# Moving the copy of the looked-back values from the sync engine's queue to ScalarE's

### What does this kernel compute?

```python
def look_around(t):                       # t: b, h, windows of 64, 64, 64
    p = jnp.pad(t, ((0, 0), (0, 0), (1, 0), (0, 0), (0, 0)))
    return jnp.concatenate([p[:, :, :w], p[:, :, 1:]], axis=3)
...
def _layer(x, wqkv, qs, ksc, wo, lg, lb, w1, b1, w2, b2):
    h = shift_token(x)                    # half of the features come from the token before
    q, k, v = jnp.split(h @ wqkv, 3, axis=-1)
    ...
    o = local_attention(q, k, v)          # 8 heads of 64, softmax(q k^T) v over 128 keys
    x = x + o @ wo
    h = shift_token(x)
    h = layer_norm(h) * lg + lb
    a, g = jnp.split(h @ w1 + b1, 2, axis=-1)
    return x + (a * gelu(g)) @ w2 + b2
```

### Which lines change?

`copy_values` goes from the sync program to the scalar program, unchanged in its waits and its two transfers. In the sync program it stood between `shift_in(b + 3)` and `shift_mid(b)`; in the scalar program it is the first thing of step b, ahead of `evac_T(b, 2)`.

```diff
@@ sync @@
-        def copy_values(v):
-            ring = v % 2
-            wait_bank(eng, emptied_of=[("v0", v), ("v1", v)], filled_by=[("PV3", v - 2)])
-            if v == 0:
-                eng.wait_ge(pool_set, CLEARS)
-            eng.dma_start(v_back[0:64, ring, :, :, :].rearrange("p t h d -> p (t h d)"),
-                          v_tok[0:64, ring, :, :, :].rearrange("p t h d -> p (t h d)")).then_inc(v_back_in[ring], 16)
-            eng.dma_start(v_back[64:128, ring, 1, :, :].rearrange("p h d -> p (h d)"),
-                          v_tok[64:128, ring, 0, :, :].rearrange("p h d -> p (h d)")).then_inc(v_back_in[ring], 16)
...
             if has(b + 3):
                 shift_in(b + 3)
-            if has(b + 1):
-                copy_values(b + 1)
             if has(b):
                 shift_mid(b)
@@ scalar @@
+        def copy_values(v):
...
         def step(b):
+            if has(b + 1):
+                copy_values(b + 1)
             if has(b):
                 evac_T(b, 2)
```

More of the change, by code:

```diff
@@ L1562, in evac_values @@
                            ACT.Copy).then_inc(empty(use), 1)
+        def copy_values(v):
+            ring = v % 2
+            wait_bank(eng, emptied_of=[("v0", v), ("v1", v)], filled_by=[("PV3", v - 2)])
+            if v == 0:
+                eng.wait_ge(pool_set, CLEARS)
+            eng.dma_start(v_back[0:64, ring, :, :, :].rearrange("p t h d -> p (t h d)"),
+                          v_tok[0:64, ring, :, :, :].rearrange("p t h d -> p (t h d)")).then_inc(v_back_in[ring], 16)
+            eng.dma_start(v_back[64:128, ring, 1, :, :].rearrange("p h d -> p (h d)"),
+                          v_tok[64:128, ring, 0, :, :].rearrange("p h d -> p (h d)")).then_inc(v_back_in[ring], 16)
         def roots(v):
```

### What did one profiled run look like?

One profiled execution on the slowest core, in us unless ns is written; L12 is line 12 of the kernel. 1 busy time (PEld: TensorE's weight loads), 2 busy tenths in 40 slices (PEclk: granted clock), 3 DMA queues, 4 the chain that ended last, 5 costly groups with the idle time before them and its releaser, 6 DMA issues.

```text
span 714.0 us, 18368 instructions
## 1 busy us (share of the span) xinstructions
PE 610.8 (86%) x6866; PEld 465.8 (65%) x6866; DVE 482.6 (68%) x966; ACT 486.3 (68%) x1016; POOL 322.7 (45%) x396
## 2 busy tenths in 40 slices
PE   3799999999999997748878989399999999998755
PEld 2567777666666664336766877377778777786645
DVE  2376787789888886265666587177777776876434
ACT  0267777778888886346646787278788777887532
POOL 4023455442133221376656574455565755564420
PEclk9999999999999999778988999699999999999967
DMA  3600000000002000031011111111110111111011
GB/s 104 164 2 2 2 1 3 2 2 2 2 1 66 12 1 1 12 103 32 2 45 32 27 40 41 28 31 39 38 39 14 34 33 39 38 32 32 10 37 30
DMA packets 36483, 21.01 MB, mean 29 GB/s; under 512 B 22522, under 2 KB 33580, under 8 KB 36396
## 3 DMA queue, kind: packets, MB, share of 16 engines
q1 hardware_dynamic: 35670, 19.51, 10.9%
q10 hardware_dynamic: 726, 0.33, 0.2%
HBM read 7.15 MB, written 1.05 MB: 11 GB/s over the span
## 4 chain that ended last, share of the span: by engine, by line
PE 30%; DMA 11%; SPq 5%; DVE 3%; issue 2%; POOL 1%; ACT 0%; DVEq 0%; POOLq 0%
DMA ffn_h1x<-x_all 7%; PE banks L1268 6%; PE banks L1372 5%; PE banks L1353 4%; PE banks L1409 3%; PE banks L1301 3%; PE banks L1340 3%; DMA ffn_hx<-x_all 3%; PE banks L1327 3%; SPq L1076 2%; SPq L1075 2%; SPq L1074 2%; PE banks L1317 1%; PE banks L1363 1%; DVE x_all L1733 1%
## 5 line engine op out<-in xcount | busy, mean ns | idle before, releaser
L650 DVE TENSOR_REDUCE attn_negmax<-banks 128x4 f32<-128x1024 f32 (+1 forms) x128 | 136.8, 1086 | 23.5 <-PE banks L397 18.9
L568 ACT ACTIVATE attn_probs<-banks 128x1024 f32<-128x1024 f32 (+1 forms) x128 | 117.4, 917 | 19.1 <-PE banks L386 15.2
L1268 PE MATMUL banks<-ffn_wqkvS,ffn_hT 128*128 128x512 f32 x288 | 88.0, 436 | 7.2 <-DVE ffn_by_sin L1683 4.0
L1524 ACT ACTIVATE ffn_probs<-banks,ffn_negmax 128x128 f32<-128x128 f32 x256 | 72.9, 371 | 19.6 <-DVE ffn_negmax L1701 19.5
L295 POOL TENSOR_SCALAR_AFFINE_SELECT attn_probs<-attn_probs 128x512 f32<-128x512 f32 x64 | 40.7, 635 | 93.8 <-ACT attn_probs L568 93.8
L284 POOL TENSOR_SCALAR x_all<-attn_y,attn_mv,attn_rstd 128x128 f32<-128x128 f32 x32 | 25.1, 793 | 105.7 <-ACT attn_rstd L586 92.9
L1213 POOL TENSOR_SCALAR ffn_hn_tok<-ffn_h1x,ffn_mv,ffn_rstd 128x128 f32<-128x128 f32 x32 | 25.7, 810 | 94.1 <-ACT ffn_rstd L1572 94.1
L1268 PEld LDWEIGHTS banks<-ffn_wqkvS,ffn_hT 128*128 128x128 f32 x288 | 54.4, 204 | 19.5 <-issue 5.5
L386 PE MATMUL banks<-attn_qm,attn_ks 32*128 32x256 f32 (+1 forms) x512 | 63.0, 323 | 4.6 <-ACT attn_probs L568 2.0
L442 PE MATMUL banks<-attn_probs,va 128*32 128x256 f32 (+1 forms) x1024 | 63.1, 365 | 3.4 <-issue 3.0
L375 PE MATMUL banks<-attn_ks,attn_qs 32*128 32x256 f32 (+1 forms) x512 | 63.2, 325 | 0.3 <-ACT attn_qs L538 0.3
(11 more groups left out here) (176 smaller groups left out, 1588.5 us busy)
## 6 DMA issues: line engine op xcount, KB each, us to landing
ffn_v_back<-ffn_v SPq DMA_DIRECT2D x16, 260.0 KB, 3.2
ffn_v_back<-ffn_v SPq DMA_DIRECT2D x16, 130.0 KB, 3.1
ffn_wqkv<-in_L_ffn_wqkv_dram SPq DMA_DIRECT2D x2, 768.0 KB, 5.6
ffn_hx<-x_all SPq DMA_DIRECT2D x16, 64.0 KB
x<-x_all SPq DMA_DIRECT2D x8, 128.0 KB
ffn_h1x<-x_all SPq DMA_DIRECT2D x16, 64.0 KB
out_dram<-x SPq DMA_DIRECT2D x4, 256.0 KB, 2.3
ffn_hx<-x_all SPq DMA_DIRECT2D x16, 63.5 KB
```

What stands on the lines that cost most here:

```text
L568: eng.activation(probs[:, u, :, :, q0:T], sh.banks[1][:, :].rearrange("p (b a q) -> p b a q", b=2, a=2)[:, :, :, q0:T], ACT.Exp, scale=SM_ ...
L650: eng.tensor_reduce(negmax[:, m % 2, t, 8 * gp:8 * gp + 8] .rearrange("p (a c b) -> p c b a", c=2, b=2)[:, jp, :, :], sh.banks[2 * (u % 2) ...
L1268: mm = eng.matmul(out, hT[:, v % 2, f, t * P:t * P + P], weights.wqkvS[v // B][:, e, column:column + INNER], start=(i == 0), stop=(i == 2))
L1524: ex = eng.activation(probs[:, g % 2, 2 * hb + ii, :], S[hb][:, ii * P:ii * P + P], ACT.Exp, bias=negmax[:, g % 2, hb, ii:ii + 1])
```

### How fast was the old version?

| what | value |
|---|---|
| median of 3 runs | 714.89 us (713.63 to 716.63) |
| profiled execution | 715.75 us, span 714.0 us, granted clock 0.944 |
| busy: TensorE, VectorE, ScalarE, GpSimd | 86%, 68%, 68%, 45% |
| value copies | 16 of 260.0 KB (3.2 us to landing), 16 of 130.0 KB (3.1 us) |

### Faster or slower?

New time over old: 1.0363, so slower.

The changed kernel takes 741.74 us (median of 4, 741.09 to 742.9) beside 715.76 us before on the same chip: ratio 1.0363, 95% interval 1.0324 to 1.0403, so 26 us slower. The profiled execution took 741.09 us, span 739.2 us, granted clock 0.939.

What follows compares the result with a forecast made beforehand. It took the steps, about 21 us each, to be tied by a loop through the residual: VectorE's add, the h1x transfer, VectorE's statistics. 714.9 plus 4.5 for delayed h1x gave 719.4; it predicted 719 us, between 711 and 730.

Steps and rivals of the forecast that it cites:

- the collision that was to cause it: At ScalarE's step start, 390 KB of values go out at the same moment as h1x, costing 4.5 us.
- if that delays h1x by half a microsecond: On the h1x flight of 5.3 us: the value copy beside it delays each by half a microsecond.
- in nine chained steps: In the two layers: about nine h1x flights on the chain, each delayed half a microsecond, cost 4.5 us.
- ScalarE's slack took its issues: At ScalarE's step head: 1.1 us lost to issues, covered by 1.79 us idle before 490.13, so counted as nothing.
- issues stall behind the sync engine's: ScalarE's issues stall behind the sync engine's 2.84 us issue: about 1.5 us a step, time 730; no separate chance.
- Taking the issues off the sync engine: Two issues, 0.52 and about 0.6 us, leave the sync engine; nothing on the chain waited for them, so no gain.
- hx land earlier: Copy no longer beside hx's tail, for which TensorE waited 6.3 us in four places: gain at most 2 to 3 us.

### Why was the prediction wrong?

**The direction held, and so did the collision that was to cause it; the cost did not.** The forecast was 719 us, between 711 and 730, because the values would go out at the same moment as h1x, the shifted residual that VectorE's statistics wait for. The kernel became slower through this, but by 26 us (715.76 to 741.74) and not by 4.5.

**The main cause is the copy's 390 KB on the DMA engines during the h1x flight.** With the kernel before left as it was, and two extra transfers at the head of ScalarE's step, the kernel took 717.0 us with 16 bytes in each row and 740.5 us with rows of the value copy's size. The bytes alone are worth 23.5 us, beside the 26 us of the change.

**First failed step: "if that delays h1x by half a microsecond".** The size had no row behind it. The flight grew from 5.34 us to between 6.75 and 7.34 us on the chain, 1.4 to 2.0 us more. The traces give a measure for it: the copies' queue was busy for 4.3% of the 16 engines' span after the change and for 0.3% with the tiny rows; 4.0% of 739.2 us in 16 copies is 1.85 us on every DMA engine per copy, by estimate. A transfer whose packets share an engine with the copy lost about that.

**Second failed step: "in nine chained steps".** A shift is three transfers, issued one after another by the sync engine, and nine was the number of h1x flights on the chain before. Two of these nine have no copy beside them, and in two more steps the chain ran through the third issue of h1x, so seven flights and two issues make nine colliding steps, which is luck. And the collision takes place in 13 steps: in the changed kernel all of them have h1x on the chain. In three of the four that were added, the chain had gone through hx, the shifted input of a later visit, which is issued behind h1x in the same queue. In the kernel before, hx was issued 1 us after the sync engine was free, so that was all the slack there was; now it waits for the third issue of h1x, which takes 4.3 us and not 2.8. Thirteen steps times 1.4 to 2.0 us of longer flight is 18 to 26 us, an upper figure for what the chain can lose by it, since the steps through hx had that slack.

**The granted clock adds to it.** Between the h1x issues at 523.80 and 609.11 us before it is 1.00, and in the stretch with the same work after, 535.02 to 628.96 us, it is 0.96. TensorE was without work for 5.5 us of the first and for 10.2 us of the second. The h1x flight that lands at 543.9 us shows how this goes: TensorE was busy for only 0.75 us between 542.0 and 545.0 us, and between 546.5 and 549.5 us its granted clock was 0.50, the lower level (1.2 GHz). In the kernel before it was busy for 1.82 of the 3 us about the landing (529.8 to 532.8) and kept 1.00. How much of the 26 us is the clock's was not separated; over the two layers TensorE's busy time for the same matmuls grew from 320.1 to 329.2 us, so the clock's part is 9 us at most, by estimate. The two stretches (start:end, length, busy us and instructions of TensorE's matmuls and weight loads, VectorE, ScalarE and GpSimd, granted clock, DMA share, GB/s), before and after:

```profile
523.80:609.11 85.31, 79.79 (x975) 66.69 (x973) 64.10 (x125) 67.88 (x159) 51.71 (x60) 1.00 0.15 33
```

```profile
535.02:628.96 93.94, 83.76 (x975) 69.46 (x973) 64.33 (x125) 68.30 (x159) 52.35 (x60) 0.96 0.14 30
```

**Why 64 KB were 5.3 us in flight.** The shift's middle transfer has 127 rows. With these cut into 112 and 15, for hx and for h1x, the changed kernel took 690.6 us and the kernel before 681.7 us, and the pieces landed after 2.0 and 2.1 us without the copy beside them. This fits that the 254 runs of 256 bytes had gone one after another, on few DMA engines if not on one. The Trainium skill ("DMA: Bandwidth & Descriptors", in the section "Why a DMA increments its semaphore by 16 and not by 1") says that a transfer from these queues uses the largest number of engines up to 16 that divides its slowest dimension on both sides, 16 for 128 rows and 1 for 127. The two runs agree with it: by this rule 112 rows use 16 engines and 15 rows use 15. The trace doesn't name the engine of a packet, so "one" itself isn't shown. The cut did not take the collision away: the pieces of 128 and 112 rows still landed 1.6 to 2.1 us later with the copy beside them. It made the flight so short that little of it was waited for: VectorE stood idle for h1x for 7.4 us in all, against 51.2 us in the changed kernel without the cut. The same page of the Trainium skill ("Issuing engines are not separate DMA queues") says that transfers from different issuing engines run on the same 16 DMA engines and interleave. The 4,308 ns of the sync engine's third issue of h1x with the full extra rows on ScalarE's queue, beside 2,782 ns with the 16-byte ones, agree.

**What was right, and what did not come.** ScalarE's slack took its issues at this place, though only just: with the tiny transfers there the kernel was at 1.002 of the time before (1.0 to 1.0039), and in four steps the second issue stood on the chain. The issues did not stall either (medians of 0.47 and 0.62 us). The rival "issues stall behind the sync engine's" did not happen: the stall came the other way round, on the sync engine. Taking the issues off the sync engine won nothing on the chain. Nor did hx land earlier, for which 2 to 3 us had been held possible: with the copy on ScalarE's queue but clear of both shifts, TensorE waited 6.2 us for hx, against 6.3 us before.

**The slack is of that place, not of ScalarE.** With the copy in the middle of ScalarE's step, clear of h1x, the flight was 5.34 us again, but the kernel took 726.1 us, 10 us over the kernel before, and the two issues were on the chain. With the copy behind the first two evacuations it took 749.1 us, so bringing these forward won nothing while the collision stayed.

### What carries over to other kernels?

Moving a transfer to another engine's queue moves its issue time, and also the moment at which its bytes meet the others. Before such a move, list what is in flight at the new moment, and charge any flight on the chain with the copy's busy time per DMA engine (its queue's share of the span, divided by the number of copies, from a run in which that queue carries little else), in every step where they overlap and not only in those that are on the chain today. And look at a small transfer with a long flight: 64 KB that take 5.3 us beside 260 KB that take 3.2 us were the sign here, and cutting the 127 rows of both shifts into 112 and 15 took 34 us off the kernel before.

### What was not expected of the hardware?

- The delay shows in the issue of a transfer that moves only 256 bytes: the third transfer of the shift took 2.78 us to issue while 127 rows went ahead of it, 4.3 us with a copy of 390 KB beside them from another queue, and 4.7 us when that copy began 0.9 us later against it. With the 127 rows cut in two, the same third transfer took 0.59 us.
- The DMA engines were about a tenth busy over the span (10.9% for the sync engine's queue before), and a collision on them still cost most of 3.6% of the kernel.
